# Clustering loop: the top part of the reciprocal by one bitwise and in place of two multiplications and subtractions

## The chip, the cores and the metric

The kernel runs on one core of a Trainium2 chip. The metric is the device time of one execution in microseconds, lower is better; where several executions were timed, their median.

## The reference

The reference is a small decoder of two layers on x of 2 x 512 x 128 in fp32, six stages in a row: an attention with a conjugate-gradient solve, an alignment by dynamic time warping, a ternary-weight feed-forward, a clustered attention, a cross attention over a context, and a mixture of experts. The change lies in the clustered attention. There, each of 2 x 16 heads hashes its 512 queries to 16 bits and sorts them into 25 clusters by ten rounds of this step:

```python
dist = jnp.sum(jnp.abs(data[:, None, :] - cent[None, :, :]), axis=-1)
lab = jnp.argmin(dist, axis=1)
oh = (lab[:, None] == jnp.arange(n_clusters)[None, :]).astype(data.dtype)
cnt = oh.sum(0)
new = oh.T @ data / jnp.maximum(cnt, 1)[:, None]
return jnp.where((cnt > 0)[:, None], new, cent)
```

The new centroids are sums of bits divided by counts, in fp32, and the next distances depend on them.

## The kernel before

The work is written by hand for five queues (TensorE, VectorE, ScalarE, GpSimd and the DMA queue of SyncE), each with its instructions in program order, and semaphores between them. The stages run one after another; each engine waits at a stage's start until VectorE, ScalarE and GpSimd have ended the one before.

The clustering stage handles the two batch elements in turn. A pass is one assignment of one batch element's 512 tokens (4 groups of 128 tokens, tokens on partitions, 16 heads x 25 clusters = 400 columns). There are 22 passes: one ahead of the loop, 20 in the loop (10 turns of 2), one behind it. Batch elements alternate, so the distances of one can be computed while the centroids of the other are made. In the text, pass k is the pass of the loop that holds the k-th call of the centroid update, k from 1 to 20.

For each group g of a pass:

- TensorE (means_distances, L1304) multiplies token codes by the centroid table, 4 matmuls of 128x100 for the even pairs of heads (early) and 4 for the odd ones (late), into two banks. ScalarE copies the late half to SBUF (means_late, L1353).
- VectorE adds the halves (means_add, L1428), takes the running minimum in each head with a scan (means_floor, L1438), and marks for each cluster whether the minimum lies behind it (means_mark, L1447). A bank is freed by L1428.
- TensorE sums the marks and the hash bits under the marks over tokens (means_sums, L1322).

The sums of the last group come at the start of the next pass. ScalarE reads them (means_first, L1361), and VectorE makes the centroids (means_centroids, L1457 to L1473), 128 partitions x 50 columns (2 groups of heads x 25 clusters). This call stands in VectorE's order between the scan and the mark of group 0. Then ScalarE spreads the centroids (means_both, L1373 and L1374), TensorE multiplies them by pick matrices (means_pick, L1284), ScalarE copies half of that (means_later, L1382), VectorE adds the other half (means_table, L1418, ahead of group 2), and ScalarE writes the table in its blocks (means_spread_table, L1393), from which TensorE takes the next pass's distances.

In means_centroids the quotient sum / count is taken in two parts. top_inv holds the leading bits of the reciprocal, few enough that top_inv * count and top_inv * sum are exact; low_inv corrects the rest. Before, top_inv comes from Dekker's split with the factor 4097 in two scalar_tensor_tensor instructions (L1466, L1467) through a temporary gap. Each step inside the update is wrapped in own(), which makes the instruction increment VectorE's own semaphore and VectorE wait for that before it goes on. In the loop the awaited value is counted per turn: MEANS_OWN = 2 * 11 increments.

GpSimd, beside the start of the loop, splits the keys and queries into bf16 parts (L1158, L1160), zeroes a 32x8192 tile (L1181) and casts four 32x2048 blocks (L1185). After that it is idle until the loop is over.

Of the kernel before, what the change touches and what calls it, by code (L numbers as in the profile page):

```python
# [7 lines left out]
I32 = mybir.dt.int32  # L8
ALU = mybir.AluOpType
# [1058 lines left out]
MARKS = CL + 1  # L1068
PASSES = B * (TURNS + 1)
RING = 3  # L1070
SPLIT = 4097.0
QUADS = H // 4
SM_SCALE = float(DH) ** -0.5
START = [int(n * (N - 1) / (CL - 1)) for n in range(CL)]
# [376 lines left out]
def means_centroids(dve, own, m, p):  # L1451

    A, s = m.A, m.sem
    dve.wait_ge(s("means_first"), p.count(1, 1))
    raw = m.bank[0][:, 0:HG * 4 * MARKS].rearrange("p (hg h n) -> p h hg n", hg=HG, h=2)
    first, pref = (A[n].rearrange("p (hg n) -> p hg n", hg=HG) for n in ("first", "pref"))
    own(dve.scalar_tensor_tensor(out=pref, in0=raw[:, 1], scalar=A["half"][:, 1:2], in1=first, op0=ALU.mult, op1=ALU.add))  # L1457
    pref = A["pref"].rearrange("p (hg what c) -> p hg what c", hg=HG, what=2)
    own(dve.tensor_tensor(A["sum_cnt"].rearrange("p (what hg c) -> p hg what c", what=2, hg=HG), pref[:, :, :, 0:CL],
                          pref[:, :, :, 1:], ALU.subtract))  # L1460
    cent = A["cent"].rearrange("p (b n) -> p b n", b=B)[:, p.b]
    own(dve.scalar_tensor_tensor(out=A["empty"], in0=A["cnt"], scalar=0.0, in1=cent, op0=ALU.is_equal, op1=ALU.mult))
    own(dve.tensor_scalar(A["cnt"], A["cnt"], 1.0, None, ALU.max))
    own(dve.reciprocal(A["inv"], A["cnt"]))

    own(dve.scalar_tensor_tensor(out=A["gap"], in0=A["inv"], scalar=SPLIT, in1=A["inv"], op0=ALU.mult, op1=ALU.subtract))  # L1466
    own(dve.scalar_tensor_tensor(out=A["top_inv"], in0=A["inv"], scalar=SPLIT, in1=A["gap"], op0=ALU.mult, op1=ALU.subtract))  # L1467
    own(dve.tensor_tensor(A["low_inv"], A["top_inv"], A["cnt"], ALU.mult))
    dve.tensor_tensor(A["quo"], A["top_inv"], A["sum"], ALU.mult)
    own(dve.scalar_tensor_tensor(out=A["low_inv"], in0=A["low_inv"], scalar=-1.0, in1=A["inv"], op0=ALU.add, op1=ALU.mult))  # L1470
    own(dve.tensor_tensor(A["low_inv"], A["low_inv"], A["sum"], ALU.mult))
    own(dve.tensor_tensor(A["quo"], A["quo"], A["low_inv"], ALU.subtract))
    dve.tensor_tensor(cent, A["empty"], A["quo"], ALU.add).then_inc(s("means_centroids"), 1)  # L1473


def means_pass_vector(dve, own, m, p):

    first, last = p.turn is None and p.n == 0, p.turn is None and p.n > 0
    for g in range(GB):
        if g == 2 and not last:  # L1480
            means_table(dve, own, m, p.next())
        means_add(dve, m, p, g)
        means_floor(dve, m, p, g)
        if g == 0 and not first and not last:
            means_centroids(dve, own, m, Pass(p.turn, p.n - 1))
        means_mark(dve, m, p, g)
# [29 lines left out]
def clus_vector(dve, own, m):  # L1516
# [38 lines left out]
    with dve.Fori(0, TURNS) as turn:  # L1555
        own.enter(turn, MEANS_OWN)
        for odd in (1, 2):
# [4 lines left out]
    clus_vector2(dve, own, m)  # L1562


MEANS_OWN = 2 * 11

# [1278 lines left out]
```

## Time and profile before

| | |
|---|---|
| Time, median of 3 runs | 1244.05 us (1243.29 to 1244.98) |
| Profiled execution, its own time | 1242.86 us |
| Its span | 1240.5 us |
| TensorE busy | 842.2 us, 68% |
| VectorE busy | 863.3 us, 70% |
| ScalarE busy | 425.2 us, 34% |
| GpSimd busy | 146.2 us, 12% |
| Share of the chain that ended last | TensorE 40%, VectorE 39%, ScalarE 8%, issue 8%, GpSimd 3%, DMA 2% |

The span is the time from the first to the last instruction of the profiled execution; its own time adds what lies around it. Busy times of engines overlap. The chain is followed back from the last instruction, at each step to what released it. In the rows below, DVE is VectorE, ACT is ScalarE, POOL is GpSimd, PE is TensorE's matmuls and PEld its weight loads; a row of the timeline merges neighbouring instructions of one kind and gives their count as x40, and square brackets hold the engine's idle time before it and who ended that. "arena" is the SBUF space of all tiles of the stage, "banks" is PSUM.

### The profile page before, as it was taken

How to read it: one execution, taken by the hardware profiler on the slowest of the kernel's cores; microseconds unless marked ns; L12 is line 12 of the kernel's file. 1: busy time of each engine (PE TensorE's matmuls, PEld its weight loads, DVE VectorE, ACT ScalarE, POOL GpSimd, SP SyncE). 2: the span in 40 equal slices, each digit the busy share in tenths (PEclk: the TensorE clock that was granted, in tenths of full speed). 3: DMA queues.
4: the chain of work that ended last, by engine and by line, in shares of the span. 5: the costliest groups of instructions: out<-in, count | busy, mean ns of one | idle time of the engine just before them, and what ended most of it. 6: DMA issues, size and time to landing. Idle time of an engine off the chain costs nothing.

```text
span 1240.5 us, 16420 instructions
## 1 busy us (share of the span) xinstructions
PE 842.2 (68%) x5686; PEld 530.3 (43%) x5699; DVE 863.3 (70%) x2125; ACT 425.2 (34%) x910; POOL 146.2 (12%) x185
## 2 busy tenths in 40 slices
PE   6700845003255768878788756899879999996887
PEld 3300324001223557777777634222234555553555
DVE  4999955875673899999999899888454454543322
ACT  4300003000031324443444343377635455543122
POOL 6000321000006550000000010000010000000363
PEclk9955887555556779999999865799989999998889
DMA  4000002010000040000000142000082000000120
GB/s 135 1 0 0 0 1 27 6 27 16 0 0 1 1 100 3 0 0 0 0 0 0 17 75 57 11 7 11 4 246 15 1 1 1 1 1 1 30 60 13
DMA packets 37391, 26.94 MB, mean 22 GB/s; under 512 B 13352, under 2 KB 33256, under 8 KB 37164
## 3 DMA queue, kind: packets, MB, share of 16 engines
q1 hardware_dynamic: 36124, 24.73, 9.0%
q0 software_dynamic: 1216, 1.59, 0.5%
q8 instruction: 26, 0.43, 0.1%
q14 instruction: 25, 0.20, 0.1%
HBM read 17.55 MB, written 5.73 MB: 19 GB/s over the span
## 4 chain that ended last, share of the span: by engine, by line
PE 40%; DVE 39%; issue 8%; ACT 8%; POOL 3%; DMA 2%; POOLq 0%; DVEq 0%; ACTq 0%; SPq 0%; another core or an unknown queue 0%
PE banks L2160 5%; PE banks L1304 4%; DVE arena L1438 4%; DVE arena L1428 3%; PE banks L2192 2%; DVE arena L472 2%; PE banks L1793 2%; DVE arena L776 2%; PE banks L2489 2%; PE banks L1284 2%; PE banks L1720 2%; PE banks L2202 2%; ACT arena L2223 2%; PE banks L1776 1%; DVE arena L775 1%
## 5 line engine op out<-in xcount | busy, mean ns | idle before, releaser
L1304 PE MATMUL banks<-arena 128*128 128x100 f32 x1408 | 182.0, 288 | 20.9 <-ACT arena L1393 20.9
L1304 PEld LDWEIGHTS banks<-arena 128*128 128x128 f32 x1408 | 171.3, 201 | 25.5 <-issue 10.6
L2289 DVE TENSOR_REDUCE arena<-banks 128x1 f32<-128x589 f32 x64 | 49.3, 771 | 101.7 <-PE banks L2161 101.7
L1438 DVE TENSOR_TENSOR_SCAN arena<-arena 128x400 f32<-128x400 f32 x88 | 89.4, 1016 | 3.0
L1969 DVE TENSOR_REDUCE arena<-banks 128x2 f32<-128x1024 f32 x64 | 75.3, 1219 | 15.2 <-PE banks L1720 15.2
L119 POOL TENSOR_TENSOR rstd<-rstd,minus_half 128x8 f32<-128x8 f32 x6 | 9.9, 1654 | 622.7 <-DVE rstd L106 430.7
L1908 ACT ACTIVATE arena<-banks 128x512 f32<-128x512 f32 x128 | 67.1, 604 | 22.9 <-PE banks L1776 16.8
L1353 ACT ACTIVATE arena<-banks 128x400 f32<-128x400 f32 x88 | 44.4, 504 | 83.9 <-PE banks L1304 83.5
L2160 PE MATMUL banks<-arena 128*128 128x512 f32 x128 | 67.2, 607 | 5.9 <-ACT arena L2223 5.9
L2250 ACT ACTIVATE arena<-banks,arena 128x589 f32<-128x589 f32 x64 | 48.2, 753 | 63.5 <-DVE arena L2290 61.4
L2223 ACT ACTIVATE arena<-banks 128x512 f32<-128x512 f32 (+1 forms) x102 | 59.8, 589 | 26.5 <-PE banks L2137 14.7
L2192 PE MATMUL banks<-arena 128*128 128x512 f32 x128 | 67.5, 609 | 0.3 <-ACT arena L2223 0.3
L1447 DVE TENSOR_TENSOR arena<-arena 128x400 bf16<-128x400 f32 x88 | 54.6, 620 | 2.3
L2202 PEld LDWEIGHTS banks<-ident,arena 128*128 128x128 f32 (+1 forms) x320 | 39.6, 144 | 33.8 <-issue 33.0
L1428 DVE TENSOR_TENSOR arena<-banks,arena 128x400 f32<-128x400 f32 x88 | 49.8, 566 | 5.7 <-PE banks L1304 5.7
L701 PE MATMUL banks<-arena 77*77 77x512 f32 x4 | 3.7, 1069 | 71.1 <-DVE arena L796 71.1
L2202 PE MATMUL banks<-ident,arena 128*128 128x128 f32 (+1 forms) x320 | 47.8, 273 | 0.0
L321 PE MATMUL banks<-ident,arena 128*128 128x128 f32 x8 | 2.0, 428 | 66.3 <-DVEq L519 66.3
L1284 PE MATMUL banks<-arena 128*128 128x100 f32 x176 | 26.7, 298 | 26.7 <-ACT arena L1374 26.5
L973 ACT ACTIVATE arena<-eps 128x1 f32<-128x1 f32 x1 | 0.2, 202 | 120.0 <-DVEq L142 120.0
L1393 ACT ACTIVATE arena<-arena 32x200 f32<-32x200 f32 x88 | 32.8, 373 | 17.6 <-DVE arena L1418 16.8
L2161 PEld LDWEIGHTS banks<-w_xWkv,arena 128*128 128x128 f32 x128 | 24.3, 190 | 30.6 <-issue 30.6
(491 smaller groups left out, 1774.0 us busy)
## 6 DMA issues: line engine op xcount, KB each, us to landing
w_m<-in_L_ffn_W_dram SPq DMA_DIRECT2D x2, 2048.0 KB, 11.5
arena<-in_L_ffn_W_dram SPq DMA_DIRECT2D x8, 256.0 KB, 5.7
clus_parts<-arena SPq DMA_DIRECT2D x1, 1536.0 KB, 5.8
w_m<-clus_parts SPq DMA_DIRECT2D x12, 128.0 KB
arena<-clus_parts SPq DMA_DIRECT2D x12, 128.0 KB
w_xWkv<-in_L_xattn_Wkv_dram SPq DMA_DIRECT2D x1, 1024.0 KB
arena<-w_m SPq DMA_DIRECT2D x2, 512.0 KB
arena<-moe_sorted SPq DMA_DIRECT2D x1, 967.5 KB, 5.5
```

Source lines behind the costliest of these rows:

```text
L1284: ins = pe.matmul(m.bank[1][:, n * PAIRS // 2 * CL:(n + 1) * PAIRS // 2 * CL], pick[:, n, :], both, start=True, stop=True)
L1304: ins = pe.matmul(out[:, four * 4 * CL:(four + 1) * 4 * CL], code[:, 2 * four + late, t], spread[:, p.b, 2 * four + late, :], start=True, ...
L1428: dve.tensor_tensor(dist[:, g % 2], m.bank[2 + 2 * p.place(g)][:, 0:H * CL], late[:, p.place(g)], ALU.add).then_inc(s("means_added"), 1)
L1438: dve.tensor_tensor_scan(floor[:, g % 2], A["restart"], dist[:, g % 2], 0.0, ALU.add, ALU.min).then_inc(s("means_floor"), 1)
L1447: dve.tensor_tensor(marks[:, p.b * GB + g, :, 1:], floor, floor[:, :, CL - 1:CL].to_broadcast([P, H, CL]), ALU.is_gt).then_inc(s("means_ma ...
L1908: act.activation(pT[:, (GB * quad + k) % 3, j, :], turned_bank(m, at), ACT.Exp, scale=SM_SCALE).then_inc(s("clus_p"), 1)
L1969: dve.tensor_reduce(mx[:, quad % 2, 2 * half:2 * half + 2, j], m.banks[:, at:at + 2, :], AX.X, ALU.max).then_inc(s("clus_s_max"), 1)
L2160: pe.matmul(bank[2 * (u % 2)], q, A["latT"][:, b * N:(b + 1) * N], start=True, stop=True)
L2192: ins = pe.matmul(bank[6 + b], v[:, b * GB + k, h, :], A["pT"][:, k * N:(k + 1) * N], start=(h == 0 and k == 0), stop=False)
L2202: ins = pe.transpose(to[:, g * P:(g + 1) * P], A["p"][:, c:c + rows], m.ident[:, :])
L2223: act.activation(out, bank[4 + r % 2][0:rows, 0:cols], ACT.Identity if bias else ACT.Copy, **bias).then_inc(s("perc_ring_read"), 1)
L2289: own(dve.tensor_reduce(A["max"][:, u:u + 1], flat[u % 2], AX.X, ALU.max))
```

## The change

Where the reciprocal inv has been made, its top part is now inv with the low 10 bits of its 32-bit pattern cleared: one tensor_scalar with a bitwise and, on views of both tiles as int32, with the constant -(1 << 10). The tile gap is no longer written. That leaves 14 significant bits, cut off and not rounded, so that the product with a count of up to 512 is exact. The update has one instruction on VectorE less, and one increment and wait on VectorE's own semaphore less, so the count per turn falls from 22 to 20. Nothing else differs in any engine's order; all lines behind L1466 move up by one.

```diff
-SPLIT = 4097.0
+TOP_BITS = -(1 << 10)
...
     own(dve.reciprocal(A["inv"], A["cnt"]))
 
-    own(dve.scalar_tensor_tensor(out=A["gap"], in0=A["inv"], scalar=SPLIT, in1=A["inv"], op0=ALU.mult, op1=ALU.subtract))
-    own(dve.scalar_tensor_tensor(out=A["top_inv"], in0=A["inv"], scalar=SPLIT, in1=A["gap"], op0=ALU.mult, op1=ALU.subtract))
+    own(dve.tensor_scalar(A["top_inv"].bitcast(I32), A["inv"].bitcast(I32), TOP_BITS, None, ALU.bitwise_and))
     own(dve.tensor_tensor(A["low_inv"], A["top_inv"], A["cnt"], ALU.mult))
     dve.tensor_tensor(A["quo"], A["top_inv"], A["sum"], ALU.mult)
...
-MEANS_OWN = 2 * 11
+MEANS_OWN = 2 * 10
```

## Rows read from the trace of the kernel before

**Rows 1.** The page, part 1: busy time, share of the span, instructions.

```profile
PE 842.2 (68%) x5686; PEld 530.3 (43%) x5699; DVE 863.3 (70%) x2125; ACT 425.2 (34%) x910; POOL 146.2 (12%) x185
```

**Rows 2.** Busy time by stretch of the clustering loop.

```profile
core 0: us, PE busy (x) PEld busy (x) DVE busy (x) ACT busy (x) POOL busy (x), PEclk, DMA share, GB/s
...
440.00:453.00 13.00, 5.16 (x32) 4.99 (x31) 12.62 (x15) 1.01 (x2) 11.74 (x5) 0.76 0.48 107
453.00:470.70 17.70, 16.59 (x161) 15.71 (x161) 14.05 (x31) 6.75 (x20) 0.00 (x0) 0.60 0.42 56
470.70:693.00 222.30, 180.46 (x2504) 166.24 (x2504) 210.19 (x475) 95.12 (x258) 0.00 (x0) 1.00 0.00 0
```

**Rows 3.** VectorE's groups, 470.7 to 693 us; the last: one line's instructions (min/median/max ns).

```profile
L1466 DVE SCALAR_TENSOR_TENSOR arena<-arena 128x50 f32<-128x50 f32 x18 | 3.8, 210 | 0.6
...
L1463 DVE TENSOR_SCALAR arena<-arena 128x50 f32<-128x50 f32 x18 | 3.4, 189 | 0.6
...
L1525 DVE TENSOR_SCALAR arena<-arena x1: 154/154/154, 397.6 to 397.6; 128x1 f32<-128x1 f32 x1
```

**Rows 4.** Timeline of VectorE, one steady pass: start us, length us, engine, line.

```profile
561.66 0.30 DVE L1457 SCALAR_TENSOR_TENSOR arena<-banks,arena 128x104 f32<-128x104 f32 x1
...
562.54 0.19 DVE L1463 TENSOR_SCALAR arena<-arena 128x50 f32<-128x50 f32 x1
562.77 0.47 DVE L1464 RECIPROCAL arena<-arena 128x50 f32<-128x50 f32 x1
563.27 0.21 DVE L1466 SCALAR_TENSOR_TENSOR arena<-arena 128x50 f32<-128x50 f32 x1
...
563.76 0.21 DVE L1468 TENSOR_TENSOR arena<-arena 128x50 f32<-128x50 f32 x1
...
567.10 0.57 DVE L1447 TENSOR_TENSOR arena<-arena 128x400 bf16<-128x400 f32 x1
567.71 0.37 DVE L1418 TENSOR_TENSOR arena<-banks,arena 128x200 f32<-128x200 f32 x1
...
573.80 0.30 DVE L1457 SCALAR_TENSOR_TENSOR arena<-banks,arena 128x104 f32<-128x104 f32 x1
```

**Rows 5.** Timeline of TensorE, the same pass.

```profile
560.52 4.71 PE L1304 MATMUL banks<-arena 128*128 128x100 f32 x40
566.17 1.14 PE L1284 MATMUL banks<-arena 128*128 128x100 f32 x8 [0.94 <-ACT arena L1374]
...
569.77 2.02 PE L1304 MATMUL banks<-arena 128*128 128x100 f32 x16 [0.95 <-ACT arena L1393]
```

**Rows 6.** Timeline of ScalarE, the same pass.

```profile
567.34 0.34 ACT L1382 ACTIVATE arena<-banks 128x200 f32<-128x200 f32 x1 [0.70 <-PE banks L1284]
```

**Rows 7.** Timeline of GpSimd and VectorE in pass 1.

```profile
437.25 6.92 POOL L1181 MEMSET w_m<- 32x8192 f32 x1 [0.15 <-POOL arena L1158]
...
440.85 3.36 DVE L1463 TENSOR_SCALAR arena<-arena 128x50 f32<-128x50 f32 x1
...
444.33 7.76 POOL L1185 CAST w_m<-blk 32x2048 bf16<-32x2048 f32 x4 [0.17 <-POOL w_m L1181]
444.75 1.54 DVE L1466 SCALAR_TENSOR_TENSOR arena<-arena 128x50 f32<-128x50 f32 x1
446.32 1.92 DVE L1467 SCALAR_TENSOR_TENSOR arena<-arena 128x50 f32<-128x50 f32 x1
...
452.08 0.20 DVE L1470 SCALAR_TENSOR_TENSOR arena<-arena 128x50 f32<-128x50 f32 x1
```

**Rows 8.** Timeline of TensorE from pass 1 to pass 2.

```profile
454.11 2.03 PE L1284 MATMUL banks<-arena 128*128 128x100 f32 x8 [8.94 <-ACT arena L1374]
...
462.78 6.77 PE L1304 MATMUL banks<-arena 128*128 128x100 f32 x40
469.39 1.06 PE L1284 MATMUL banks<-arena 128*128 128x100 f32 x8
```

**Rows 9.** The line L1457: its instructions over the span.

```profile
L1457 DVE SCALAR_TENSOR_TENSOR arena<-banks,arena x20: 299/301/303, 440.0 to 682.7; 128x104 f32<-128x104 f32 x20
```

## Prediction

> **What bounds the kernel now.** The part of the page on busy time comes first: VectorE is busy for 863.3 us of the span of 1240.5, TensorE for 842.2 [rows 1]. Neither share says who holds the clustering loop, which is where the change lies, so the busy time by stretch comes next [rows 2]. From 470.7 to 693 us, the loop's third pass to the end of its twentieth, VectorE works 210.19 of 222.30 us, TensorE 180.46, ScalarE 95.12, GpSimd nothing, and TensorE has its full clock (granted 1.00). From 453 to 470.7 the picture is another: TensorE works 16.59 of 17.70 us at a granted clock of 0.60, and VectorE 14.05. From 440 to 453 GpSimd works beside VectorE.
>
> The timeline of VectorE shows one steady pass, from one L1457 to the next: 561.66 to 573.80, 12.14 us [rows 4]. There are 20 such passes with a call of the centroid update [rows 9]. In it VectorE goes from one instruction to the next without an idle stretch. The one place where another engine sets its start is L1418 at 567.71: the L1447 before it ends at 567.10 + 0.57 = 567.67, and ScalarE's L1382, which L1418 reads, ends at 567.34 + 0.34 = 567.68 [rows 4, 6]. This is a tie, but both sides of it start from the end of the centroid update: VectorE goes on to the next tokens, and ScalarE copies the centroids, TensorE multiplies them by the pick matrices (L1284), ScalarE reads that (L1382). TensorE waits 0.94 us ahead of L1284 and 0.95 ahead of the next distances, both for ScalarE [rows 5]. So a pass is held by VectorE, with TensorE nearly a microsecond behind it.
>
> **The change, part by part.** Each centroid update loses two SCALAR_TENSOR_TENSOR of 128x50 (L1466, L1467) and gains one TENSOR_SCALAR of 128x50, and each of the two calls in the loop's body has one increment and one wait on VectorE's own semaphore less. No other engine's work changes, and no DMA.
>
> *Removed.* L1466 starts at 563.27 and what follows the pair, L1468, at 563.76: 0.49 us for the two, gaps and waits included [rows 4]. They take 210 ns each, in all 18 of the steady calls [rows 3].
>
> *Added.* The trace has no bitwise operation. The nearest row is L1463: the same instruction, the same 128x50, 4-byte elements from SBUF to SBUF with a constant. It takes 189 ns [rows 3] and holds the next start back by 562.77 - 562.54 = 0.23 us [rows 4]. From below, a TENSOR_SCALAR on one element took 154 ns [rows 3], so about 0.19 with the gap. From above, the dearest operation on 128x50 is the reciprocal, 0.47 us, 563.27 - 562.77 = 0.50 from start to start. I take 0.23, since only the operation and the elements' type differ. The saving of a call is 0.49 - 0.23 = 0.26 us, and between -0.01 and 0.30 by the bounds.
>
> L1463's 189 ns against the 210 of the operations with two inputs is a difference of 21 ns. The Trainium skill, VectorE: DVE Perf Modes, section on the perf-mode tier table, says that a tensor_scalar on fp32 in SBUF makes two results a cycle and a two-input operation one. The trace agrees for L1463 (189 against 210 ns). Should the raw-bit form run at one result a cycle, the sum would be 18 x 0.02, or 0.4 us, smaller than the one below.
>
> *Passes 3 to 20.* The update is on VectorE's path, and the centroids that ScalarE waits for come earlier by the same 0.26, so both sides of the tie at L1418 move together. What does not move with them is the block of 40 distance matmuls from 560.52 to 565.23, which must end before L1284 at 566.17 [rows 5]. That cover is 0.94 us and 0.26 of it goes. 18 x 0.26 = **4.7 us**, with 0 and 18 x 0.30 = 5.4 at the bounds.
>
> *Pass 2.* Here TensorE holds the path. Its block of 40 starts at 462.78 at the low clock, takes 6.77 us, and L1284 follows at 469.39 with no idle time ahead of it [rows 8]. The centroids are ready earlier and wait. Counted at **0**; if TensorE were at its full clock in this pass, 0.26 would come on top.
>
> *Pass 1.* Here GpSimd decides. L1463 takes 3.36 us in place of 0.19, and it ends at 444.21, just after GpSimd's memset does (437.25 + 6.92 = 444.17). Then L1466 and L1467 take 1.54 and 1.92 us, and L1468 and L1469 as long, while GpSimd makes four casts in 7.76 us (1.94 each), which end at 452.09, and L1470 at 452.08 takes 0.20 again [rows 7]. So each of four VectorE instructions waits out one cast, whatever its own work is. With one instruction fewer, L1470 becomes the fourth of them, and the end of the stall stays at 452.09, since GpSimd's casts run back to back. What remains of the saving is about the 0.20 us of L1470 less its overlap with the one before: **0.15 us** (an estimate; 0 at the low end, and a whole cast, 1.95, at the high end).
>
> The Trainium skill, SBUF — State Buffer, section Who interferes with whom, has the same rule: a VectorE instruction with two SBUF inputs waits for a GpSimd instruction that reads SBUF, and one in a 2-port mode waits for any; the loser waits for the whole instruction. It speaks against more than 0.15 us in this pass, and this trace agrees (3.36 us at L1463 against 0.19 when GpSimd is idle).
>
> *After the loop.* The last pass and all later stages wait for the marks of the pass before; nothing in them starts by a fixed time, so they move as a block.
>
> **The sum.** 4.7 + 0.15 + 0 = 4.8 us. The profiled execution took 1242.86 us, 2.4 around its span of 1240.5, and would take 1238.0. It lies 1.2 us under the median of the three runs, 1244.05, and I take the 4.8 off the median: **1239.2 us**, 0.39% less. About 0.2% (2.5 us) is what a measurement of this kernel can tell from no change.
>
> **The rivals.**
>
> *The bitwise operation is dear, or the instruction is otherwise no cheaper than the pair.* If it takes as long as the reciprocal, the pair's 0.49 us becomes 0.50, and the time stays at 1244. For it: no bitwise row in the trace. Against: the operations on 128x50 take 189 or 210 ns whatever they compute, and the reciprocal alone stands out [rows 3, 4].
>
> *A whole cast is saved in pass 1.* If the freed instruction takes its cast with it, because the new one slips in between memset and casts or does not wait for them, and the three behind it wait for three casts only, pass 1 gives 1.95 and the total is 6.6 us: 1237.4. Against: the casts are queued back to back, so the fourth meets whatever comes then.
>
> *Slower: the clock of TensorE.* After the stall of pass 1 TensorE runs at half rate, and at 0.60 on the mean up to 470.7 [rows 2]; the eight matmuls of L1284 take 2.03 us there and 1.14 later [rows 5, 8]. A pass at half rate has 6.77 - 4.71 = 2.06 us more in the 40 matmuls, 0.89 more in L1284, and by the same 0.89 for eight about 2.7 more in the remaining 24: 5.6, less the 1.9 of waits shown, so 3.7 us longer. If the clock came back three passes later, 11 us would be lost against 4.8 won, and the kernel would take about 1250. It is slower than before from two such passes on. Against: the change makes TensorE's share of the loop higher, not lower (180.46 of some 217.6 us in place of 222.3), and the stall that precedes the low clock is as long as before. For: the return of the clock is one event, and which later stages are hit can shift with the start.
>
> **How the numbers follow.** Forecast 0.78 (4.8 us less); a whole cast saved 0.08 (1237.4); no saving 0.10 (1244); the clock 0.04 (1250). Faster by over 0.2%: 0.78 + 0.08 = 0.86; within 0.2%: 0.10; slower by over 0.2%: 0.04. The range: at the low end 5.4 + 1.95 = 7.4 us less, 1236.7; at the high end I stop at 1242.2, short of no saving (the 0.10 and the 0.04 lie above it), which still covers a saving of 0.18 a call with the 1 us by which single runs lie off the median.
>
> **What would show it right or wrong.** In the changed kernel's profile: 20 TENSOR_SCALAR on the new line, 18 of them at about 190 ns (210 if one result a cycle); a distance of 11.88 us from L1457 to L1457 in the steady stretch, in place of 12.14; TensorE's wait ahead of L1284 near 0.7 in place of 0.94 us; L1418 still level with L1382; in pass 1 the new instruction, two after it and L1469 (L1470 of before) at 1.5 to 1.9 us, and the stall ending level with GpSimd's last cast; in pass 2 no idle time of TensorE ahead of L1284. The prediction is wrong if the new row takes over 0.35 us, if the period moves by less than 0.15 us, if VectorE shows new idle time ahead of L1418 or L1428, or if the granted clock of the steady stretch is under 1.00.

## The result

The changed kernel takes 1242.05 us, the median of 20 executions (1240.34 to 1244.80), against 1244.48 for 20 of the kernel before (1240.58 to 1247.27). The ratio is 0.9982, with a 95% interval of 0.9974 to 0.9989: 2.2 us less, between 1.4 and 3.2. The direction was right and the time lies in the range, but 4.8 us were forecast, and the gain is less than half of that.

Part 1 of the page of the changed kernel, to be read beside [rows 1]:

```profile
PE 850.8 (69%) x5699; PEld 533.4 (43%) x5699; DVE 859.0 (69%) x2105; ACT 425.4 (34%) x910; POOL 146.0 (12%) x185
```

The profiled execution took 1242.40 us with a span of 1240.7. That of the kernel before had a span of 1240.5 and took 1242.86. By the two spans nothing was gained at all. VectorE is busy for 4.3 us less, as it should be, and TensorE for 8.6 us more, with the same matmuls in both (13 of their records are missing in the profile of before, x5686 against x5699, so a part of the 8.6 is that).

**In the loop nearly everything came as forecast.** First the stretches of the loop, whose steady part now ends at about 688 us, then VectorE's groups in it:

```profile
core 0: us, PE busy (x) PEld busy (x) DVE busy (x) ACT busy (x) POOL busy (x), PEclk, DMA share, GB/s
...
453.00:470.70 17.70, 16.93 (x161) 16.04 (x161) 13.49 (x29) 6.42 (x19) 0.00 (x0) 0.59 0.53 60
470.70:688.00 217.30, 180.20 (x2491) 166.16 (x2488) 205.88 (x456) 95.17 (x258) 0.00 (x0) 1.00 0.00 0
```

```profile
L1466 DVE TENSOR_SCALAR arena<-arena 128x50 int32<-128x50 int32 x18 | 3.4, 190 | 0.6
L1463 DVE TENSOR_SCALAR arena<-arena 128x50 f32<-128x50 f32 x18 | 3.4, 190 | 0.6
```

The new instruction takes 190 ns, as L1463 does (189 before, 190 now). One steady pass on VectorE, then TensorE and ScalarE in it, beside [rows 4 to 6]:

```profile
559.92 0.30 DVE L1457 SCALAR_TENSOR_TENSOR arena<-banks,arena 128x104 f32<-128x104 f32 x1
...
561.52 0.19 DVE L1466 TENSOR_SCALAR arena<-arena 128x50 int32<-128x50 int32 x1
561.74 0.21 DVE L1467 TENSOR_TENSOR arena<-arena 128x50 f32<-128x50 f32 x1
...
565.09 0.57 DVE L1447 TENSOR_TENSOR arena<-arena 128x400 bf16<-128x400 f32 x1
565.70 0.37 DVE L1418 TENSOR_TENSOR arena<-banks,arena 128x200 f32<-128x200 f32 x1
...
571.79 0.30 DVE L1457 SCALAR_TENSOR_TENSOR arena<-banks,arena 128x104 f32<-128x104 f32 x1
```

```profile
564.16 1.14 PE L1284 MATMUL banks<-arena 128*128 128x100 f32 x8 [0.68 <-ACT arena L1374]
```

```profile
565.33 0.34 ACT L1382 ACTIVATE arena<-banks 128x200 f32<-128x200 f32 x1 [0.70 <-PE banks L1284]
```

From L1457 to L1457 it is 571.79 - 559.92 = 11.87 us, in place of 12.14. L1466 costs 561.74 - 561.52 = 0.22 from start to start, in place of 0.49 for the pair. The tie at L1418 is still there: VectorE is done at 565.66, ScalarE at 565.67, and L1418 starts at 565.70. TensorE's wait ahead of the pick matmuls fell from 0.94 to 0.68 us. The granted clock is 1.00.

Pass 1 on VectorE, and GpSimd's casts in it, beside [rows 7]:

```profile
444.79 1.52 DVE L1466 TENSOR_SCALAR arena<-arena 128x50 int32<-128x50 int32 x1
446.35 1.93 DVE L1467 TENSOR_TENSOR arena<-arena 128x50 f32<-128x50 f32 x1
448.31 1.92 DVE L1468 TENSOR_TENSOR arena<-arena 128x50 f32<-128x50 f32 x1
450.15 0.20 DVE L1469 SCALAR_TENSOR_TENSOR arena<-arena 128x50 f32<-128x50 f32 x1
450.38 1.80 DVE L1470 TENSOR_TENSOR arena<-arena 128x50 f32<-128x50 f32 x1
452.22 0.21 DVE L1471 TENSOR_TENSOR arena<-arena 128x50 f32<-128x50 f32 x1
```

```profile
444.37 7.75 POOL L1185 CAST w_m<-blk 32x2048 bf16<-32x2048 f32 x4 [0.17 <-POOL w_m L1181]
```

L1466, L1467 and L1468 wait out three casts. L1469 has no wait of its own ahead of it and slips through between two casts, and L1470 waits out the fourth. The casts end at 452.12. Before, L1470 took 0.20 us right after them, and two more instructions followed it and L1471; now only L1471 and L1472 are left. The centroids are ready 0.3 us earlier where 0.15 was forecast.

Pass 2 on TensorE, beside [rows 8]:

```profile
462.45 7.15 PE L1304 MATMUL banks<-arena 128*128 128x100 f32 x40
469.44 1.06 PE L1284 MATMUL banks<-arena 128*128 128x100 f32 x8
```

As forecast, L1284 follows the 40 matmuls with no idle time, so pass 2 gains nothing. The block of 40 now takes 7.15 us in place of 6.77: the clock came back at a later place of the work (from 467 to 469 us the granted clock is 0.85 in place of 0.97), and the 0.3 us of pass 1 are gone again.

The first instruction of ScalarE behind the loop, before and after:

```profile
702.12 0.95 ACT L1837 ACTIVATE arena<-arena 128x896 f32<-128x896 f32 x1 [3.29 <-DVE arena L1447]
```

```profile
697.55 0.95 ACT L1836 ACTIVATE arena<-arena 128x896 f32<-128x896 f32 x1 [3.30 <-DVE arena L1447]
```

It starts 4.57 us earlier. Up to here the sum of 4.8 us nearly holds. The span, though, is 0.2 us longer, so the stretch from this instruction to the end takes 1240.7 - 697.55 = 543.2 us against 1240.5 - 702.12 = 538.4: 4.8 us more for the same instructions.

**Behind the loop the clock differs.** Busy time by stretch from 697 to 1200 us, of the kernel before and then of the changed one:

```profile
core 0: us, PE busy (x) PEld busy (x) DVE busy (x) ACT busy (x) POOL busy (x), PEclk, DMA share, GB/s
697.00:722.00 25.00, 13.05 (x140) 8.56 (x139) 21.39 (x44) 8.76 (x17) 4.01 (x6) 0.75 0.42 57
...
780.00:806.00 26.00, 21.53 (x103) 4.73 (x102) 22.28 (x37) 9.97 (x18) 0.00 (x0) 0.85 0.04 9
...
895.00:920.00 25.00, 16.69 (x61) 7.94 (x62) 14.70 (x43) 5.11 (x8) 3.49 (x11) 0.80 0.51 183
...
1130.00:1200.00 70.00, 50.07 (x230) 32.10 (x228) 21.20 (x64) 14.85 (x25) 24.25 (x23) 0.83 0.14 37
```

```profile
697.00:722.00 25.00, 14.14 (x130) 8.75 (x130) 20.63 (x45) 10.31 (x19) 4.01 (x6) 0.57 0.52 73
...
780.00:806.00 26.00, 24.32 (x108) 5.95 (x110) 20.88 (x29) 11.19 (x21) 0.00 (x0) 0.77 0.04 9
...
895.00:920.00 25.00, 16.73 (x60) 7.65 (x52) 14.78 (x43) 5.64 (x10) 3.49 (x11) 0.86 0.60 205
...
1130.00:1200.00 70.00, 49.66 (x221) 31.71 (x220) 21.27 (x64) 14.06 (x23) 24.36 (x24) 0.80 0.13 37
```

TensorE's clock is lower from 697 to 722 us (0.57 against 0.75), from 780 to 806 (0.77 against 0.85) and from 1130 to 1200 (0.80 against 0.83), and clearly higher only from 895 to 920 (0.86 against 0.80). The second of these is the clearest. It is in the second half of the clustering stage, where TensorE computes scores and VectorE takes their maxima. TensorE's timeline there, of the kernel before and of the changed one:

```profile
794.04 0.60 PE L1720 MATMUL banks<-w_m 96*128 96x512 bf16 x2 [0.53 <-DVE arena L1969]
795.17 0.60 PE L1720 MATMUL banks<-w_m 96*128 96x512 bf16 x2 [0.52 <-DVE arena L1969]
796.30 0.61 PE L1720 MATMUL banks<-w_m 96*128 96x512 bf16 x2 [0.53 <-DVE arena L1969]
...
797.87 0.60 PE L1776 MATMUL banks<-w_m 128*128 128x512 bf16 x2
```

```profile
789.52 0.61 PE L1719 MATMUL banks<-w_m 96*128 96x512 bf16 x2 [0.39 <-DVE arena L1968]
790.66 0.61 PE L1719 MATMUL banks<-w_m 96*128 96x512 bf16 x2 [0.53 <-DVE arena L1968]
791.79 2.17 PE L1719 MATMUL banks<-w_m 96*128 96x512 bf16 x4 [0.52 <-DVE arena L1968]
793.75 1.06 PE L1775 MATMUL banks<-w_m 128*128 128x512 bf16 x2
...
798.78 0.60 PE L1775 MATMUL banks<-w_m 128*128 128x512 bf16 x2
```

In both, TensorE works at its full clock (2.4 GHz) at first, 0.60 us for two matmuls of 96x512, and waits 0.5 us for VectorE before each pair. In the changed kernel the clock then falls to half (1.2 GHz): two matmuls of 128x512 take 1.06 us in place of 0.60, TensorE has no waits left, and VectorE now waits for it. It is back at the full clock by 798.78. In the kernel before there is no such drop in this execution.

What the drop costs can be read from two reads of ScalarE around it, of the kernel before and of the changed one:

```profile
792.55 0.58 ACT L1897 ACTIVATE w_m<-banks 32x512 bf16<-32x512 bf16 x1 [0.24 <-PE banks L1763]
...
802.63 0.59 ACT L1897 ACTIVATE w_m<-banks 32x512 bf16<-32x512 bf16 x1 [0.99 <-PE banks L1763]
```

```profile
789.17 0.58 ACT L1896 ACTIVATE w_m<-banks 32x512 bf16<-32x512 bf16 x1 [0.24 <-PE banks L1762]
...
801.27 0.58 ACT L1896 ACTIVATE w_m<-banks 32x512 bf16<-32x512 bf16 x1 [0.99 <-PE banks L1762]
```

They are 10.08 us apart before and 12.10 in the changed kernel. So the drop costs 2.0 of the 4.8 us. The same instruction of before comes 792.55 - 702.12 = 90.4 us behind the first one of ScalarE, that of the changed kernel 789.17 - 697.55 = 91.6: 1.2 us are lost ahead of the drop. The remaining 1.6 us are lost behind 1130 us.

### The profile page after: what moved, and what is told of

Same layout as the page of the kernel before. It is cut to its first block, busy times and chain, and to the rows that moved or that the text cites. A ratio compares the mean times of both kernels' runs of the same rounds, so it can differ in the third digit from the quotient of the medians.

```text
span 1240.7 us, 16393 instructions
## 1 busy us (share of the span) xinstructions
PE 850.8 (69%) x5699; PEld 533.4 (43%) x5699; DVE 859.0 (69%) x2105; ACT 425.4 (34%) x910; POOL 146.0 (12%) x185
## 4 chain that ended last, share of the span: by engine, by line
DVE 40%; PE 38%; issue 9%; ACT 8%; POOL 3%; DMA 2%; DVEq 0%; POOLq 0%; SPq 0%; ACTq 0%
PE banks L2159 5%; DVE arena L1438 4%; DVE arena L1428 3%; PE banks L2191 2%; PE banks L1792 2%; DVE arena L472 2%; DVE arena L776 2%; PE banks L2488 2%; PE banks L1719 2%; PE banks L1284 2%; PE banks L2201 2%; PE banks L1775 2%; ACT arena L2222 2%; PE banks L1304 1%; DVE arena L775 1%
## 5 line engine op out<-in xcount | busy, mean ns | idle before, releaser
L1284 PE MATMUL banks<-arena 128*128 128x100 f32 x176 | 26.5, 297 | 20.8 <-ACT arena L1374 20.6
```

Source lines behind the costliest of these rows:

```text
L1284: ins = pe.matmul(m.bank[1][:, n * PAIRS // 2 * CL:(n + 1) * PAIRS // 2 * CL], pick[:, n, :], both, start=True, stop=True)
```

## The experiments

The theories: **A**, the gain of the loop is whole in each execution and what comes behind varies independently of it; **B**, what counts is where the work behind the loop lies against the moments at which the clock changes, and the change moves it to a worse place; **C**, the loop gains less in most executions; **C'**, a fixed share of any gain is given back; **D**, the drop among the scores is not what matters. The twelve kernels were timed in three groups of four, in the order below, each group on one chip with its own executions of the kernel before (27, 18 and 20 of them). A ratio stands against the kernel before of the same group, so kernels of different groups are best compared by their ratios. The changed kernel itself ran only for the result (0.9982) and in the first group (0.9969). "The rest" below is the span less the start of ScalarE's first instruction behind the loop, as above.

**The changed kernel again.**

> The changed kernel itself, once more. In the two profiles at hand the loop gave 4.6 us (the last centroid update starts at 678.3 in place of 682.7, and the first ScalarE instruction after the loop 4.6 earlier) and all of it was lost later in the stretches where TensorE's clock falls and returns, by 3.2 us from 704 to 801 and 1.6 us from 1150 to 1190; the medians of many runs show 2.2 us less. Theory A (the gain of the loop is whole in each run, and what comes after the loop varies by a few us with where TensorE's clock changes, independently of the change): the loop ends 4.6 us earlier again, and the later stretch is longer or shorter than in the first profile; the ratio to the kernel before comes nearer to 0.9963. Theory B (the loop's gain is there, but the stages behind it give back about half of it regularly, since they start at another moment of the clock's pattern): the same in the loop, the later stretch as long as in the first changed profile or about 2.4 us longer than before on the mean, ratio about 0.998. Theory C (the loop itself gains less in most executions): the loop ends less than 3 us earlier.

Measured: 1242.00 us, ratio 0.9969 (0.9955 to 0.9984). The last centroid update starts at 677.8 us, against 678.3 and 682.7, so C falls; in the other profiles of the changed kernel with additions it starts between 676.0 and 678.8. The rest is 543.1 us, as in the first profile of the changed kernel, which is what B expects. The ratio is nearer to A's 0.9963, but B's 0.998 lies in its interval too.

**Fillers for TensorE in the unit steps, on the kernel before and on the changed one.** The unit steps are the eight steps of the stage's first part behind the loop, most of them from 722 to 780 us, in which TensorE transposes and multiplies what VectorE and ScalarE hand it. A filler is a small matmul whose result nobody reads.

```diff
+FILL = 24
...
+def fill(pe, m):
+
+    for _ in range(FILL):
+        pe.matmul(m.bank[3][:, 256:384], m.identb[:, :], m.identb[:, :], start=True, stop=True)
...
+        fill(pe, m)
         pe.wait_ge(s("clus_rest"), u + 1)
```

> The kernel before, with 24 small bf16 matmuls (128x128, into columns of a PSUM bank that nobody reads) put into TensorE's queue ahead of each of the eight unit steps behind the loop, where TensorE works at half clock and waits for others. If the clock's return decides the time behind the loop (A and B), the granted clock from 720 to 800 us rises from 0.58 to over 0.8, and the scores from 785 on run at the full clock from their start: 2 to 5 us faster than before and less scatter from run to run. If the clock there decides nothing, the time stays within 1 us of the kernel before, or is longer by what the fillers delay.

Measured: 1244.02 us, ratio 0.9978 (0.9962 to 0.9995), which is 2.7 us less by the ratio, and more scatter than before, not less (1238.09 to 1246.38).

The stretches of the unit steps and of the scores in it:

```profile
722.00:780.00 58.00, 47.16 (x298) 35.82 (x298) 52.30 (x119) 22.42 (x43) 0.00 (x0) 0.67 0.28 58
780.00:806.00 26.00, 22.35 (x96) 5.25 (x96) 21.61 (x36) 9.57 (x18) 0.00 (x0) 0.74 0.03 7
```

The clock rose in the unit steps, from 0.50 to 0.67, less than expected. The scores still ran at 0.74 on the mean in the profiled execution: the drop among them is there, and the rest is 541.4 us.

> The changed kernel with the same fillers as the run beside it. Theory A and B alike: with the clock's pattern behind the loop made even, the whole gain of the loop is seen, 4.6 us less than the kernel before with fillers (the later loss around 1150 to 1190 may still blur it by 1.5). Theory C: 2 to 3 us less.

Measured: 1237.99 us, ratio 0.9932 (0.9917 to 0.9947). Against the same filler on the kernel before the ratios differ by 0.0046, 5.7 us, at an uncertainty of about 2.8. So with these fillers the loop's whole gain of 4.6 us can be in the time. It does not tell A from B.

**4.4 us of useless work behind the loop, on the changed kernel.**

```diff
     own.leave(TURNS)
+    for _ in range(20):
+        own(dve.tensor_scalar(A["gap"].bitcast(I32), A["inv"].bitcast(I32), TOP_BITS, None, ALU.bitwise_and))
```

> The changed kernel with 20 more bitwise instructions on VectorE, each with its wait, once behind the loop and ahead of the last pass: 20 x 0.22 = 4.4 us, so everything behind starts within 0.2 us of when it does before. It leaves nothing out. Theory A: 4.4 us more than the changed kernel, about the kernel before (1244.3) on the mean. Theory B: the give-back goes too, so the time is that of the kernel before, and only 2.4 us more than the changed kernel. The two differ in the distance to the changed kernel of the same call, 4.4 or 2.4.

Measured: 1244.86 us, ratio 1.0000 (0.9990 to 1.0010): the time of the kernel before, and 0.0031 or 3.9 us more than the changed kernel of this group (about 2.2 uncertain). This lies between 2.4 and 4.4 and decides nothing. Nor did the work come to lie where it does before: in the profile ScalarE's first instruction behind the loop starts at 700.58, 3.0 us later than in the changed kernel and still 1.5 earlier than before.

**What all executions show.** Each execution of the three groups, and each one of the changed kernel for the result comes with its mean granted clock; those of the kernel before for the result do not. In the three groups there are 65 of the kernel before. In 22 of them the mean clock is 0.827 or more, and they take 1242.9 us on the mean; the other 43 take 1246.1. Of the 29 executions of the changed kernel (20 and 9) none reaches 0.827; they take 1241.9. Against the 43 the change gains 4.2 us, close to the loop's gain. The kernel before spends a third of its executions in a pattern of the clock that is 3.2 us cheaper, and the changed kernel rarely does. The profile of the kernel before, with its 0.830, is one of that third. The line at 0.827 was drawn after the executions were seen, and it is a little too strict for the changed kernel: with 4.6 us less at the full clock, the same time at half clock gives a mean clock that is 0.0007 lower. Three of its executions have 0.826 (1236.1, 1241.1 and 1241.7 us). By the time at half clock, 431.5 us or less, it is 22 of 65 against 3 of 29. Time at half clock, worked out as twice the span times one less the mean clock, is 433.2 us for the kernel before (27 executions, standard error 1.2) and 439.5 for the changed one (20, standard error 0.9); over all 65 and all 29 it is 433.4 and 439.5. This needs no line drawn, and is the firmer form of the same finding.

**1.3 and 2.6 us of useless work in the last pass, on the changed kernel.** The second kernel has four instructions at each place in place of two.

```diff
         means_mark(dve, m, p, g)
+        if last and g < 3:
+            for _ in range(2):
+                own(dve.tensor_scalar(m.A["gap"].bitcast(I32), m.A["inv"].bitcast(I32), TOP_BITS, None, ALU.bitwise_and))
```

> The changed kernel with two more bitwise instructions behind the marks of each of the first three groups of the last pass, each with its wait: 6 x 0.22 = 1.3 us once, on VectorE's path, with no long idle time of TensorE. It leaves nothing out. What is known so far: in the changed kernel TensorE is at half clock for 439.5 us of the span on the mean of its runs, in the kernel before for 433.2, and in all profiles the clock's changes behind the loop lie at nearly the same moments of the span (it returns at 1155.0, 1155.5, 1155.0 us) whether the work comes early or late. Theory A (the two effects are independent): 1.3 us more than the changed kernel, 1243.3, half clock for 439.5 us. Theory B (what counts is where the work behind the loop lies against those moments): the delay costs nothing or even wins, 1241 to 1242.4, and the time at half clock goes down towards 433 us.

Measured: 1242.29 us, ratio 0.9965 (0.9950 to 0.9981), by the ratios no slower than the changed kernel. The twelve executions are of two kinds: three with a clock of 0.828 take 1237.1 to 1237.8 us, eight with 0.820 to 0.823 take 1240.6 to 1243.7, and one lies between (0.827, 1241.2).

> The same with four more instructions in each of the three places, 12 x 0.22 = 2.6 us once. Theory A: 2.6 more than the changed kernel, 1244.6. Theory B: the distance to the changed kernel is not in proportion to the 1.3 and 2.6 us of the two kernels: together with the 4.4 us of the tail delay (3.2 measured) the four points lie on stairs and not on a line.

Measured: 1238.79 us (1237.53 to 1239.76), ratio 0.9951 (0.9933 to 0.9969). Twice the useless work made the kernel 3.5 us faster on the median than the one beside it in the same group (2.4 on the mean, about 1.5 uncertain), where A has it 1.3 slower. Against the changed kernel, timed in other groups, the ratio is lower by 0.0031 (result) or 0.0018 (first group): 3.9 us at an uncertainty of about 2.4, or 2.2 at about 2.9. A has no room for this: it expects about 1.000. Six of the seven executions have a clock of 0.828 or 0.829. So with 0, 1.3, 2.6 and 4.4 us of useless work, 0 of 29, 4 of 12, 6 of 7 and 0 of 11 executions reach 0.827: up and down again (3, 4, 6 and 0 by the time at half clock). The stretch of the scores in it has nearly the full clock:

```profile
780.00:806.00 26.00, 23.59 (x127) 5.69 (x126) 22.73 (x31) 13.68 (x26) 0.00 (x0) 0.94 0.04 8
```

The first ScalarE instruction behind the loop starts at 698.5, 0.9 later than in the changed kernel, and the rest is 537.0 us against 543.2. (In this profiled execution pass 2 was 1.3 us shorter too, as the clock returned earlier in it.)

**Less work in the loop, on the changed kernel.** The first kernel leaves out the bitwise instruction, and with it the exact two-part quotient. The second leaves out the first of the two added lines too, and the instruction behind takes cnt in its place, so its centroids are not those of the reference. The awaited counts follow (MEANS_OWN is 2 * 9 and 2 * 8).

```diff
-    own(dve.tensor_scalar(A["top_inv"].bitcast(I32), A["inv"].bitcast(I32), TOP_BITS, None, ALU.bitwise_and))
-    own(dve.tensor_tensor(A["low_inv"], A["top_inv"], A["cnt"], ALU.mult))
-    dve.tensor_tensor(A["quo"], A["top_inv"], A["sum"], ALU.mult)
+    own(dve.tensor_tensor(A["low_inv"], A["inv"], A["cnt"], ALU.mult))
+    dve.tensor_tensor(A["quo"], A["inv"], A["sum"], ALU.mult)
```

> The changed kernel without the bitwise instruction; the products take the whole reciprocal, so the exact two-part quotient is left out. The loop loses another 0.22 us in each of the 18 steady passes, 4.0 us, so it ends 8.6 us before that of the kernel before (last centroid update at 674.3). Theory A: 4.0 less than the changed kernel, 1238.0. Theory B: between 2 and 6 less, depending on where the later work comes to lie; the time at half clock tells in which sense. Theory C' (the stages behind give back a fixed share of whatever the loop gains, about 40%): 2.4 less, 1239.6.

Measured: 1232.03 us, ratio 0.9897 (0.9876 to 0.9918).

> The same with the product of reciprocal and count left out too (the correction is computed from other numbers, so the centroids are not the reference's; no time depends on them). The loop loses 0.47 us a pass against the changed kernel, 8.5 us in 18, TensorE's wait ahead of the pick matmuls (0.68 us) falls to about 0.2 and does not vanish. Theory A: 8.5 less than the changed kernel, 1233.5. Theory C': 5 less, 1237. Theory B: 8.5 within 2 either way.

Measured: 1231.73 us, ratio 0.9898 (0.9878 to 0.9919). The line L1457 in the two, the last number ahead of the semicolon being the start of the last update:

```profile
L1457 DVE SCALAR_TENSOR_TENSOR arena<-banks,arena x20: 299/299/301, 439.4 to 673.8; 128x104 f32<-128x104 f32 x20
```

```profile
L1457 DVE SCALAR_TENSOR_TENSOR arena<-banks,arena x20: 299/299/302, 439.3 to 669.1; 128x104 f32<-128x104 f32 x20
```

The first kernel's loop ends 4.5 us before the changed kernel's (673.8 against 678.3) and the kernel is about 10 us faster. The second one's ends 4.7 us before that and the kernel is not faster at all. The rest is 537.4 us in the first and 541.6 in the second. So C' falls: there is no fixed share. The loop's time goes down in even steps; what stands behind it costs about 537 us in one profile and about 542 in the other. That this depends on where it comes to lie is B's reading of it.

**Fillers among the scores, on the kernel before and on the changed one.**

```diff
+        if 10 <= n <= 13:
+            pe.wait_ge(s("clus_base"), 4)
+            for _ in range(8):
+                pe.matmul(bank[7][:, 0:P], m.identb[:, :], m.identb[:, :], start=True, stop=True)
         if n < SCORES:
             scores(pe, m, n)
```

> The kernel before with 8 small bf16 matmuls ahead of each of four score steps (the 10th to the 13th) in the second half of the clustering stage, where TensorE waits 0.5 us for VectorE before each score and where, in most profiles, the clock falls to half for 7 us soon after its return (793.7 to 800.5 us in the changed kernel's). They leave nothing out. So far: of 45 executions of the kernel before, 15 have a mean granted clock of 0.827 or more and take 1242.8 us on the mean, the other 30 take 1246.2; of 29 executions of the changed kernel none has, and they take 1241.9. Theory B (the change moves later work so that it nearly always meets the second drop of the clock, which the kernel before misses in a third of its executions): with that drop filled, the executions lie closer together, near the fast third: 1242 to 1243.5. Theory D (the two kinds of execution differ by something else than this drop): no change, 1244 to 1246 with the old scatter.

Measured: 1243.05 us (1240.39 to 1245.97), ratio 0.9989 (0.9978 to 1.0001). Nine of twelve executions have a clock of 0.827 or more, where without the filler it is a third. The median is where B has it, but the interval reaches to no change, and the scatter stayed, which B had narrower. By itself this run does not tell B from D.

> The changed kernel with the same matmuls. Theory B: the second drop is gone, the whole 4.6 us of the loop are seen against the kernel before with the same matmuls, and the time is 1237.5 to 1239. Theory D: 1242, as the changed kernel.

Measured: 1238.91 us (1233.94 to 1240.51), ratio 0.9938 (0.9918 to 0.9957). TensorE's timeline among the scores and two of its stretches:

```profile
791.04 0.61 PE L1723 MATMUL banks<-w_m 96*128 96x512 bf16 x2
791.48 0.61 PE L1684 MATMUL banks<-identb 128*128 128x128 bf16 x8
792.17 0.61 PE L1723 MATMUL banks<-w_m 96*128 96x512 bf16 x2
...
793.30 0.61 PE L1723 MATMUL banks<-w_m 96*128 96x512 bf16 x2
```

```profile
780.00:806.00 26.00, 25.33 (x148) 7.45 (x149) 22.00 (x30) 12.03 (x22) 0.00 (x0) 0.90 0.04 9
...
895.00:920.00 25.00, 17.62 (x51) 8.13 (x51) 14.35 (x45) 7.23 (x13) 3.49 (x11) 0.80 0.67 223
```

The fillers (L1684) stand in the former waits, the score pairs start 1.13 us apart as before, the clock stays full to the end of the scores (the 0.90 are from the time ahead of its return), and the work at half rate is gone. By the medians the changed kernel gains 3.1 us by it (its ratio falls by 0.0044 against the result and by 0.0031 against the first group), the kernel before 1.2, and between the two with fillers there are 0.0051, 6.3 us, at an uncertainty of about 2.8. So D falls as far as the drop costs the changed kernel time. It is not the whole difference, though: without the drop the six executions still fall apart, two with a clock of 0.829 and 0.830 at 1235.9 and 1233.9 us, four with 0.823 to 0.825 at 1238.9 to 1240.5. The profile is of one of the four, and its rest is 539.9 us. The two reads of ScalarE around the former drop are 10.08 us apart in it, as before; the stretch ahead of them takes 91.5 us, as long as in the changed kernel.

**2.6 us of useless work in the last pass, on the kernel before.** The edit is that of e6_last_12.

> The kernel before with 12 useless bitwise instructions in the last pass, four behind each of the first three groups' marks, 2.6 us once, as in the kernel e6_last_12, where they made the changed kernel 3.2 us faster (1238.8, 7 executions). If that was the place of the later work against the clock's moments (B), there is no reason for the kernel before to gain too, as its later work then lies 4.6 us further on: between 1 us less and 3 us more than before. If delays in the last pass help by themselves, whatever the place (another mechanism, such as the feed of the first part behind the loop), it gains 3 us as well: 1241.5.

Measured: 1249.30 us (1244.34 to 1251.10), ratio 1.0034 (1.0020 to 1.0047), 4.2 us slower (2.5 to 5.8). The same edit that makes the changed kernel faster adds 4 to this one, at least as much as its own 2.6. So it is not that a delay there helps. The expectation had 3 us as its upper end; the sign is as B has it, the size a little beyond.

**Both fillers on the changed kernel.** It leaves nothing out.

> The changed kernel with the fillers of both places (24 matmuls ahead of each of the eight unit steps, as in e3_warm_after, and 8 ahead of four score steps): the candidate for the fastest version. By B the first filler was worth about 4 us on the changed kernel (1238.0) and the second 3 to 4, partly the same drop: 1234.5 to 1237. If it is slower than 1238, the fillers stand in the way of the work.

Measured: 1235.55 us (1234.02 to 1237.46), ratio 0.9927 (0.9912 to 0.9941), 9.1 us less than the kernel before and the fastest here that leaves nothing out. Its stretch of the scores is at the full clock:

```profile
780.00:806.00 26.00, 25.05 (x164) 8.13 (x156) 23.37 (x35) 15.11 (x29) 0.00 (x0) 1.00 0.04 9
```

**All fourteen profiles together.** With the drop of the clock among the scores the rest takes 541.4 to 543.2 us (the changed kernel twice, and the runs with the first filler on both kernels, the tail delay, the 1.3 us and the second of the shortened loops: seven). Without it the rest takes 536.0 to 538.4 (the kernel before, the score fillers on it, the 2.6 us on both kernels, the first of the shortened loops, and both fillers: six), and 539.9 in the one with the score fillers on the changed kernel.

The drop itself is 2.0 us of this difference, in every one of them: the two reads of ScalarE around it are 10.08 or 10.09 us apart in the seven without it, and 11.92 to 12.26 in the seven with it. The others lie elsewhere. From ScalarE's first instruction behind the loop to the first of the two reads it takes 89.3 to 91.6 us where nothing is filled into the unit steps, with and without the drop, and the stretches at about 900 us and behind 1130 us differ by up to 1.0 and 1.7 us. So the drop is the largest single part, and in these profiles most of the others come with it, but it is not the whole. A profile is also not always typical of its kernel: that of the 2.6 us on the kernel before is its fastest execution by 3.3 us.

## Why the prediction was wrong, point by point

- **The instruction** (0.49 us become 0.23): right, 0.22. The rival of a dear bitwise operation is out.
- **Passes 3 to 20** (4.7 us): right. The period is 11.87 us where 11.88 was forecast, the tie at L1418 moved as a whole, and TensorE's cover shrank to 0.68 us. The loop gave 4.4 us up to its last update and 4.57 up to ScalarE's first instruction behind it.
- **Pass 2** (0): right in its mechanism. In the profile it took back the gain of pass 1, as the clock's return did not move with the work.
- **Pass 1** (0.15): the stall did end with GpSimd's last cast, and no whole cast was saved. It gave 0.3 us, since not L1469 but L1470 became the fourth instruction held.
- **After the loop** (0, "nothing in them starts by a fixed time, so they move as a block"): this step failed. The work's order and its releases did not change, but TensorE's clock did: it fell and returned at other places of the work. With 2.2 us measured, 2.4 of the loop's 4.6 were given back here (1.4 to 3.2 by the interval of the ratio). An execution of the kernel before with the lower mean clock costs 3.2 us more than one with the higher, and the change turned the share of the cheaper ones from 22 of 65 into 0 of 29 by that line: 3.2 x 0.34 is 1.1 us of the 2.4 (less, if three of the 29 are counted among the cheaper). An estimate that needs no line between the two kinds: over the 65 executions, each us more at half clock goes with 0.27 us more of time, and the changed kernel has 6.1 us more at half clock, so 1.6 us. The remainder is not accounted for; the interval alone is 0.9 wide to each side, and the first group of the experiments gave a gain of 3.9 us (ratio 0.9969).
- **The clock as a rival** had 0.04 and was looked for in the wrong place. It was priced as passes of the loop at half rate. The loop's clock was 1.00 in both. (The price was low as well: it took the 6.77 us of pass 2 for a block at half clock, but the clock was back at 0.97 from 467 to 469 us, within that block.) What was to be priced is the half clock of the stages behind: the profile of before had 0.75 and 0.85 in two stretches there, so each of them could come out differently.
- **The profile as a yardstick.** The profiled execution of before lay 1.2 us under the median of three, and was read as scatter. It was one of the third with the cheaper pattern of the clock. Set against it, the changed profile shows no gain; set against the other two thirds, the change is worth 4.2 us.

What stays open: why the share of executions with the higher clock depends so strongly on a shift of 1 to 3 us. In the first profiles the clock's changes lay within a us of each other, as the expectations say; over all fourteen they are up to 3 us apart against the span's start, so they are not tied to it closely, and yet hardly an execution of the changed kernel reached the better pattern. Only profiled executions record where the clock changes, so the others can't be sorted by it. With it stays open that the place of the work against the clock's changes, and nothing else of each kernel, sets that share: B is the theory that is left, and no run moves the clock's changes by themselves. Open too is how the 2.4 us divide among the stretches (only the profiled executions show them: in the first pair 1.2 us ahead of the drop, 2.0 in it and 1.6 behind 1130 us), and what else tells the two kinds of execution apart, since the scatter stayed with either filler on the kernel before.

## What to carry to other kernels

A saving on the path of one stage can be lost in a later stretch in which TensorE's clock falls or returns. Where the profile shows stretches with a granted clock between 0.5 and 1, give each a price of its own and widen the range by it, in both directions. Before believing a single pair of profiles, compare many executions of both kernels by their time at half clock; the mean clock also moves with the execution's length. And where TensorE waits half a microsecond again and again in front of work that needs its full clock, small matmuls into unused columns of PSUM are worth trying: here, in two places together, they took the changed kernel from 1242.0 to 1235.6 us, more than the change itself gave.

## What the runs showed of the hardware

- Useless work can pay: of two kernels timed side by side, the one with 12 extra instructions on VectorE (2.6 us) was 3.5 us faster on the median than the one with 6. The same 12 added 4.2 us to the kernel before.
- TensorE's clock at half for about 6.8 us among the scores, 792 to 799 us in the changed kernel, cost 2.0 us of time and not 3.4, since TensorE had waited for VectorE there.
- The clock's return need not move with the work. Behind the matmuls of L2418 (L2417 now) ScalarE's first read starts at 1145.53 in the profile of before and at 1144.15 in that of the changed kernel, 1.38 apart; its read at the return of the clock starts at 1155.51 and 1155.04, and one after the next return at 1189.45 and 1189.64, so that the order is reversed.
- The Trainium skill, TensorE: Matmul & The Clock Gate, section on the HAM clock gate, has the clock's timing free-running, not reset by a kernel's start. By that the cost of the later stages should be the same on the mean for any shift of the work. The fourteen profiles agree as far as the clock's changes lie up to 3 us apart in them; the shares of executions with the higher clock (6 of 7 with 2.6 us of useless work, 0 of 11 with 4.4 us; 22 of 65 before, 0 of 29 after the change) do not, nor do their times at half clock (426.5 and 440.2 us; 433.4 and 439.5), and what they show decides.
- A bitwise and on an int32 view of 128x50 fp32 in SBUF takes 190 ns on VectorE, the same as a tensor_scalar with a maximum in fp32 (189).
- An instruction of VectorE with two SBUF inputs that follows its predecessor without a wait (L1469) can pass between two casts of GpSimd, at 450.15 us for 0.20, where its neighbours take 1.8 to 1.9 us each.
